# Second attention: keys and queries stacked by transfers, value matmuls of two key tiles together

### What does this kernel compute?

```python
fused = x @ w_qkv.T + b_qkv
q, k, v = ...   # q: 8 groups x 4 heads x 8 dims, k and v: 8 groups x 8 dims
sim = jnp.einsum('bgrsd,bgtd->bgrst', q, k) / math.sqrt(HEAD_DIM)
attn = jax.nn.softmax(sim, axis=-1)
out = jnp.einsum('bgrst,bgtd->bgrsd', attn, v)
return out.transpose(0, 3, 1, 2, 4).reshape(Bx, Sx, MODEL_DIM) @ w_out.T + b_out
```

### Which lines change?

- The selector matmuls, their constants and the two copies of their results go. SyncE's queue copies instead, for each unit, the stacked rows from one tile to another in the on-chip memory: four transfers of 24 rows for the keys (one for each head) and one of 96 rows for the queries. For that, the high parts of queries and keys are written twice, side by side with the low part. GpSimd's four multiplications a unit, which masked the keys for each head, go; the rows of the stacks that stay constant are written once at the start.
- The rows of a stack are ordered anew: 96 rows of parts, then two rows of maxima for each head.
- The value matmuls of two key tiles are issued together: in slot 9 for the first two, in slot 1 of the next stage for the last two (before: in slots 8 and 12, and 0 and 2 of the next stage). There are four tiles of exponentials (before: two).
- The projections of the next batch all stand in slot 13 of three stages, in the order queries, keys and values, queries.
- Three of the first four loads of the second mixture's weights wait for the last value matmul (before: for the last stack).

```diff
-        qc_hi, qc_lo = tr(KH, S), tr(KH, S)
-        kc_hi, kc_lo = tr(S), tr(S)
+        qc, kc = tr(KH, 3, S), tr(3, S)
         qs = [tr(S) for _ in range(2)]
-        qm = [tr(S) for _ in range(2)]
         km = [tr(R, S) for _ in range(4)]
-        mz = tr(QT, R, 32)
+        mz = tr(QT, P)
+        qm_both = place("qm", on1 + 4104, [P, 2, S], f32r)
+        qm = [qm_both[:, n, :] for n in range(2)]
         kv = tf(S)
         va = tf(QT, NG, 32)
-        pt = [tf(R, S) for _ in range(2)]
+        pt = [tf(R, S) for _ in range(2)] + [place(f"pt{n + 2}", c, [P, R, S]) for n, c in enumerate((aw1 + 2 * AW1 + 1024, xt1 + 8192))]
...
+            never = QT * R
             if s == NG + 1:
-
-                return {"maxima": 1, "values": 4, "stack_k": 6, "stack_q": 9, "outputs": 14, "project": QT * R}
-            if following and s in (NG - 3, NG - 2):
-                return {"maxima": 1, "stack_k": 5, "stack_q": 9, "outputs": 11, "project": 13}
-            return {"maxima": 1, "stack_k": 5, "stack_q": 9, "outputs": 14, "project": QT * R}
+                return {"maxima": 1, "project": never, "values": 4, "outputs": 14}
+            if following and NG - 3 <= s < NG:
+                return {"maxima": 1, "project": 13, "values": never, "outputs": 11}
+            return {"maxima": 1, "project": never, "values": never, "outputs": 14}
...
+            def stack_keys(u):
+                b, g = u // NG, u % NG
+                if g == 0:
+                    sp.wait_ge(b_lo, 3 * b + (2 if b else 1))
+                if u:
+                    sp.wait_ge(b_kd, u * R * 16)
+                if u < 4:
+                    sp.wait_ge(b_km, u + 3)
+                else:
+                    sp.wait_ge(b_st, 2 * QT * (u - 3))
+                for r in range(R):
+                    sp.dma_start(km[u % 4][24 * r:24 * r + 24, r, :].bitcast(f32),
+                                 kc[g * HD:(g + 1) * HD].bitcast(f32)).then_inc(b_kd, 16)
+
+            def stack_queries(u):
+                b, g = u // NG, u % NG
+                if g % 4 == 0:
+                    sp.wait_ge(b_lo, 3 * b + (3 if g else 1 if b else 2))
+                if u:
+                    sp.wait_ge(b_qd, u * 16)
+                if u >= 2:
+                    sp.wait_ge(b_qm, u - 1)
+                else:
+                    sp.wait_ge(b_km, u + 1)
+                sp.dma_start(qs[u % 2][0:24 * R, :].bitcast(f32),
+                             qc[g % 4 * 32:g % 4 * 32 + 32, g // 4].bitcast(f32)).then_inc(b_qd, 16)
+
+            for u in range(B * NG):
+                stack_keys(u)
+                stack_queries(u)
...
+                if n == 1:
+                    sp.wait_ge(b_pv, 2 * B * NG)
...
-            def key_copies(b, g):
-                pool.wait_ge(b_ks, b * NG + (g + 1))
-                for r in range(R):
-                    ins = nc.gpsimd.tensor_tensor(km[g % 4][:, r, :], ks, head_rows[:, r:r + 1].broadcast_to([P, S]),
-                                                  ALU.mult)
-                ins.then_inc(b_km, 1)
+            for n in range(2):
+                nc.gpsimd.memset(qs[n].bitcast(u32), 0).then_inc(b_km, 1)
+            for n in range(4):
+                nc.gpsimd.tensor_tensor(km[n], zero[:, 0:1].unsqueeze(2).broadcast_to([P, R, S]),
+                                        max_rows.unsqueeze(2).broadcast_to([P, R, S]), ALU.add).then_inc(b_km, 1)
...
-            def stack_q(g):
-                nc.tensor.matmul(psum[:, 0, :], selq[:, 0, g % 4, :], qc_hi[:, g % NG // 4, :], start=True, stop=False)
-                nc.tensor.matmul(psum[:, 0, :], selq[:, 1, g % 4, :], qc_lo[:, g % NG // 4, :],
-                                 start=False, stop=True).then_inc(b_sq, 1)
-
-            def stack_k(g):
-                nc.tensor.matmul(psum[:, 0, :], selk[:, 0, g % NG, :], kc_hi[:], start=True, stop=False)
-                nc.tensor.matmul(psum[:, 0, :], selk[:, 1, g % NG, :], kc_lo[:],
-                                 start=False, stop=True).then_inc(b_sk, 1)
...
-            def values(b, g, t):
-
-                pe.wait_ge(b_ex, b * (2 * NQ) + ((g * QT + t) * 2 + 2))
-                if t == 0 and g >= 1:
+            def values(b, g, h):
+
+                pe.wait_ge(b_ex, b * (2 * NQ) + (g * 2 * QT + 4 * h + 4))
+                if h == 0 and g >= 1:
                     pe.wait_ge(b_ot, b * NG + g)
-                if t == 0 and g % NG == 0:
+                if h == 0 and g % NG == 0:
                     pe.wait_ge(b_va, b + (g // NG + 1))
-                for r in range(R):
-                    ins = nc.tensor.matmul(psum[32 * r:32 * r + 32, 7, :], va[:, t, g % NG, :], pt[t % 2][:, r, :],
-                                           start=(t == 0), stop=(t == QT - 1), tile_position=(0, 32 * r))
+                for t in (2 * h, 2 * h + 1):
+                    for r in range(R):
+                        ins = nc.tensor.matmul(psum[32 * r:32 * r + 32, 7, :], va[:, t, g % NG, :], pt[t][:, r, :],
+                                               start=(t == 0), stop=(t == QT - 1), tile_position=(0, 32 * r))
                 ins.then_inc(b_pv, 1)
...
-            VALUED = (8, 12)
+            VALUED = 9
...
                         if front:
-                            pe.wait_ge(b_km, b * NG + (s + 1))
+                            pe.wait_ge(b_kd, b * (NG * R * 16) + (s + 1) * R * 16)
+                            pe.wait_ge(b_qd, b * (NG * 16) + (s + 1) * 16)
                     if front:
                         scores(b, s, i)
-                    if i in (0, 2) and s >= 2:
-                        values(b, s - 2, QT - 2 + i // 2)
                     if i == turn["maxima"] and back:
                         if s == 2:
                             pe.wait_ge(b_on, b * NG + 1)
-                        if s <= 2:
-                            pe.wait_ge(b_qs, b * NG + (s + 1))
-                        elif not last and s in (NG - 2, NG - 1):
+                        if not last and s in (NG - 2, NG - 1, NG):
                             pe.wait_ge(b_lo, b * 3 + (s - (NG - 2) + 4))
-                        else:
+                        elif s >= 3:
                             pe.wait_ge(b_on, b * NG + (s - 1))
                         maxima_t(b, s - 1)
+                    if i == 1 and s >= 2:
+                        values(b, s - 2, 1)
                     if i == TRANSPOSED[0] and back:
                         pe.wait_ge(b_qm, b * NG + s)
                     if back:
                         if i in TRANSPOSED:
                             scores_t(b, s - 1, TRANSPOSED.index(i))
-                        if i in VALUED:
-                            values(b, s - 1, VALUED.index(i))
-                    projects = following and NG - 3 <= s < NG
-                    if i == turn["project"] and projects:
-                        if s < NG - 1:
-
-                            pe.wait_ge(b_on, b * NG + s)
-                        project(s - (NG - 3), b + 1, psum[:, 0, :])
+                        if i == VALUED:
+                            values(b, s - 1, 0)
+                    if i == turn["project"]:
+                        pe.wait_ge(b_on, b * NG + s)
+                        project((0, 2, 1)[s - (NG - 3)], b + 1, psum[:, 0, :])
...
-                    if i == turn["stack_k"] and stacks:
...
-            def stack_q(b, g):
-                act.wait_ge(b_sq, b * NG + (g + 1))
-                copy(qs[g % 2], psum[:, 0, :]).then_inc(b_qs, 1)
-
-            def stack_k(b, g):
-                act.wait_ge(b_sk, b * NG + (g + 1))
-                if g >= 1:
-                    act.wait_ge(b_km, b * NG + g)
-                nc.scalar.activation(ks, psum[:, 0, :], ACT.Identity, bias=kone).then_inc(b_ks, 1)
...
-                            if g * QT + t >= 2:
-                                act.wait_ge(b_pv, b * (NG * QT) + (g * QT + t - 1))
-                            nc.scalar.activation(pt[t % 2][:, 2 * h:2 * h + 2, :], psum[:, 3 + 2 * h:5 + 2 * h, :],
+                            if g >= 1 and t % 2 == 0:
+                                act.wait_ge(b_pv, b * (NG * 2) + (2 * g + t // 2 - 1))
+                            nc.scalar.activation(pt[t][:, 2 * h:2 * h + 2, :], psum[:, 3 + 2 * h:5 + 2 * h, :],
                                                  ACT.Exp, scale=float(HD) ** -0.5).then_inc(b_ex, 1)
...
-            copy(awr[1][:, 2 * AW1:2 * AW1 + NSELQ + NSELK], raw_sel[:]).then_inc(s_wh, 1)
```

More of the change, by code:

```diff
@@ L33 @@
 AW1 = KH * (H + 2 * NG * HD) + KH * H + KH * (E1 + 1)
-NSELQ = 2 * 4 * P
-NSELK = 2 * NG * P
 NJ = T // P
@@ L41, with program @@
 BF = 6 + 3 + 2 * E1 + 2 * H
-def program(nc, x_in, aw0_in, aw1_in, sel_in, ws0_in, moe0_in, moe1_in, pad_in, const_in, bias_in, out):
+def program(nc, x_in, aw0_in, aw1_in, ws0_in, moe0_in, moe1_in, pad_in, const_in, bias_in, out):
     f32, f32r = mybir.dt.float32, mybir.dt.float32r
@@ L84, in program @@
```

(148 more changed lines are left out.)

11 lines of the change are left out of this document (1 added, 10 removed).

### What did one profiled run look like?

One profiled execution on the slowest core, in us unless ns is written; L12 is line 12 of the kernel. 1 busy time (PEld: TensorE's weight loads), 2 busy tenths in 40 slices (PEclk: granted clock), 3 DMA queues, 4 the chain that ended last, 5 costly groups with the idle time before them and its releaser, 6 DMA issues.

```text
span 1199.6 us, 18666 instructions
## 1 busy us (share of the span) xinstructions
PE 1038.4 (87%) x5872; PEld 765.5 (64%) x5872; DVE 767.4 (64%) x1557; ACT 626.4 (52%) x960; POOL 512.8 (43%) x469
## 2 busy tenths in 40 slices
PE   4898998389999415899999999999999985999996
PEld 3676886379999314555555555555555464888885
DVE  6586554355555185898798878887888743344436
ACT  6224544565555224476666666666666663444431
POOL 3301777784544472422223435543442143433341
PEclk9899999799999757999999999999999997999997
DMA  6861223555444450000000000000000134233252
GB/s 226 322 260 52 99 97 113 194 160 154 127 135 127 170 215 1 1 1 1 1 1 9 32 14 28 35 26 18 26 27 2 53 96 128 76 106 107 85 208 113
DMA packets 41597, 109.37 MB, mean 91 GB/s; under 512 B 6232, under 2 KB 23384, under 8 KB 40856
## 3 DMA queue, kind: packets, MB, share of 16 engines
q1 hardware_dynamic: 28560, 71.79, 17.7%
q0 software_dynamic: 11808, 32.37, 7.3%
q10 hardware_dynamic: 1152, 4.19, 0.9%
HBM read 73.87 MB, written 52.42 MB: 105 GB/s over the span
## 4 chain that ended last, share of the span: by engine, by line
PE 64%; issue 11%; DVE 10%; POOL 9%; DMA 3%; ACT 3%; DVEq 0%; ACTq 0%; SPq 0%; POOLq 0%
PE psum L794 12%; PE psum L815 10%; PE psum L803 9%; POOL xg L424 5%; PE psum L597 4%; PE psum L599 4%; PE psum L598 4%; DVE work_f L1656 2%; PE psum L583 2%; PE psum L608 2%; DVE x L1508 2%; PE psum L511 2%; PE psum L512 2%; PE psum L513 2%; DMA stage<-in_moe 1%
## 5 line engine op out<-in xcount | busy, mean ns | idle before, releaser
L1656 DVE TENSOR_REDUCE work_f<-psum 128x1 f32<-128x512 f32 x512 | 348.2, 689 | 73.7 <-PE psum L794 70.2
L1177 ACT ACTIVATE work_f<-psum 128x1024 f32<-128x1024 f32 x256 | 251.9, 1027 | 60.4 <-PE psum L803 58.7
L478 POOL TENSOR_TENSOR work_r<-work_f,const 128x512 fp32r<-128x512 f32 x128 | 129.1, 1039 | 281.6 <-ACT work_f L1155 281.6
L794 PE MATMUL psum<-work_r 128*128 128x512 f32 x512 | 221.4, 440 | 10.1 <-DVE work_f L1656 6.1
L431 POOL DMA_INDIRECT yk<-yb,dest x134 | 128.8, 961 | 151.6 <-ACT yb L1034 124.7
L794 PEld LDWEIGHTS psum<-work_r 128*128 128x128 f32 x512 | 96.3, 189 | 141.9 <-DVE work_f L1656 116.5
L803 PE MATMUL psum<-work_r 128*128 128x512 f32 x512 | 163.1, 400 | 0.8 <-ACT work_f L1177 0.8
L815 PE MATMUL psum<-work_f 128*32 128x512 f32 x1024 | 136.6, 605 | 0.1
L424 POOL DMA_INDIRECT xg<-xn,slot x112 | 108.7, 970 | 31.8 <-issue 29.8
L597 PE MATMUL psum<-wexp,xbh 128*128 x268 | 103.9, 388 | 19.0 <-POOL wexp L500 12.2
L803 PEld LDWEIGHTS psum<-work_r 128*128 128x128 f32 x512 | 95.2, 190 | 23.5 <-ACT work_f L1177 5.7
(11 more groups left out here) (217 smaller groups left out, 2200.9 us busy)
## 6 DMA issues: line engine op xcount, KB each, us to landing
xb<-xg SPq DMA_DIRECT2D x67, 258.0 KB
xg<-in_pad SPq DMA_DIRECT2D x1, 10320.0 KB
yg<-yk SPq DMA_DIRECT2D x20, 512.0 KB, 9.3
stage<-in_moe SPq DMA_DIRECT2D x16, 608.0 KB, 4.9
xg<-in_pad SPq DMA_DIRECT2D x1, 7224.0 KB
stage<-in_moe SPq DMA_DIRECT2D x16, 384.0 KB, 3.5
yg<-yk ACTq DMA_DIRECT2D x8, 512.0 KB, 14.0
yk<-yb,dest POOLq DMA_INDIRECT x134, 2.4
```

The source lines that it names most:

```text
L478: ins = nc.gpsimd.tensor_tensor(km[g % 4][:, r, :], ks, head_rows[:, r:r + 1].broadcast_to([P, S]), ALU.mult)
L794: nc.tensor.matmul(psum[:, 1 + i % 2, :], qs[g % 2][:, t * P:(t + 1) * P], km[g % 4][:, r, :], start=True, stop=True).then_inc(b_sn, 1)
L1177: nc.scalar.activation(pt[t % 2][:, 2 * h:2 * h + 2, :], psum[:, 3 + 2 * h:5 + 2 * h, :], ACT.Exp, scale=float(HD) ** -0.5).then_inc(b_ex, 1)
L1656: v.reduce_max(mx[:, s % 2, i:i + 1], psum[:, 1 + i % 2, :], AX.X).then_inc(b_mx, 1)
```

### How long did it take before?

| what | value |
|---|---|
| time, median of 3 runs | 1196.29 us (1196.19 to 1200.38) |
| profiled execution, own time / span | 1201.43 us / 1199.6 us |
| TensorE busy in the span | 1038.4 us (87%) |
| VectorE busy | 767.4 us (64%) |
| ScalarE busy | 626.4 us (52%) |
| GpSimd busy | 512.8 us (43%) |

### What happened to the run time?

The kernel now needs 3.6% more time.

| | before | after |
|---|---|---|
| time, median | 1201.42 us (1196.19 to 1202.85) | 1243.17 us (1240.89 to 1248.33) |
| ratio, 95% interval | | 1.0359 [1.0339, 1.038] |
| span of the profiled execution | 1199.6 us | 1242.9 us |

The account below looks back on a forecast made before the run. The prediction took VectorE and TensorE to alternate in setting the second attention's pace. 31 units x 1.8 us = 56 us, less about 4 us of start-up, made +52 us: 1248 us, range 1212 to 1272.

Parts of the forecast that it names:

- VectorE sets the pace in score slots, TensorE in value blocks.: Second attention: the two engines alternate in setting the pace; sixteen reductions of 0.688 us take VectorE 11.0 of 14.08 us a unit.
- Idle time of VectorE grows from 1.2 to 3.1 us a unit, a unit by 1.8 us.: Second attention: joined value blocks leave VectorE idle longer, a unit reaching about 15.9 us; 31 units x 1.8 us = 56 us.
- The gaps behind the joined blocks: VectorE's idle time after each joined value block: about 1.1 us at slot 1 and about 2.0 us at slot 9.
- The 0.52 us of idle time at 714.92 us: Kernel before: a value block of 1.06 us was said to leave VectorE idle for 0.52 us, with only two banks filled.
- The block in slot 9 starts late for the fourth exponential.: The joined block at slot 9 also needs the fourth exponential, which takes 1.03 us, so it starts some 0.7 us late.
- No wait for the transfers.: Second attention: the transfers run units ahead, so no wait for them was expected.
- The removal of the stacking matmuls gives little.: Four matmuls a unit, at most 1.6 us of TensorE, stood where VectorE set the pace, so removing them gives little.
- Start-up about 4 us shorter.: Kernel start: without selector loading and ScalarE's copies, about 4 us were to be saved.

### Why was the prediction right?

**The cause.** The change makes the kernel 3.6% slower (ratio 1.0359 [1.0339, 1.038]) because the value matmuls of two key tiles are issued in one go. VectorE takes the maxima from two PSUM banks of scores; during a joined block of 1.92 us on TensorE it finishes what is left in them and waits for the next scores. Two runs show this from both sides. With the stacking by transfers kept and the blocks separated again, the kernel took 1189.0 us; with only the blocks joined and the selector matmuls kept, it took 1262.08 us. In the table a plain unit is one without a projection in it, and "transfers" stands for the transfers with all the rest of the change.

| | blocks of one tile | blocks of two tiles |
|---|---|---|
| selector matmuls | 1201 us, plain unit 14.02 us | 1262 us, plain unit 16.03 us |
| transfers | 1189 us, plain unit 13.86 us | 1243 us, plain unit 15.33 us |

Joining costs 54 to 61 us; the transfers with the rest of the change save 12 to 19 us. The change is the sum of the two.

The records show why joining costs, although TensorE gets through two tiles sooner. From the start of a block to VectorE's next reduction it is 1.53 us with one tile and 2.40 us with two. What VectorE still has to do at the start covers as much of that. It covers 1.5 and 1.3 us for the single blocks in slots 0 and 2, where VectorE also adds the maxima and normalises, and 0.8 us for those in slots 8 and 12. Joined, the work left covers the time once instead of twice: 1.1 us in slot 1, and 0.23 us in slot 9, where VectorE works on while the block waits for the exponential.

**"VectorE sets the pace in score slots, TensorE in value blocks."** Right in what was drawn from it, but in the score slots the two are nearly level. In the kernel before, a slot with a score and two other matmuls takes TensorE 0.70 us, with no gap in it:

```profile
903.97 0.39 PE L794 MATMUL psum<-work_r 128*128 128x512 f32 x1
904.20 0.40 PE L785 MATMUL psum<-work_r,aw 128*128 128x512 f32 x1
904.43 0.39 PE L786 MATMUL psum<-work_r,aw 128*128 128x512 f32 x1
904.67 0.40 PE L794 MATMUL psum<-work_r 128*128 128x512 f32 x1
```

VectorE's reductions, where scores lie ready, follow each other at 0.66 us. So TensorE sets the pace there, and VectorE stands 0.04 us behind it. It fits this that four matmuls fewer a unit, 0.93 us of TensorE at 0.23 us each, gave back only 0.16 us of a plain unit (14.02 to 13.86 us, with the blocks separate).

**"Idle time of VectorE grows from 1.2 to 3.1 us a unit, a unit by 1.8 us."** The mechanism was right, the size of this term was off: a plain unit grew by 1.31 us (14.02 to 15.33), and the attention as a whole by 41.5 us, where the forecast had 31 x 1.8 = 56. The growth of the idle time itself was close: 1.74 us measured (1.83 to 3.57), 1.9 forecast, of which the sum took 1.8. What the forecast left out is that VectorE catches up: its busy time in a unit fell from 12.18 to 11.78 us, because its reductions, kept at TensorE's 0.70 us before, follow each other at 0.66 us when scores lie ready. The gaps behind the joined blocks were forecast as 1.1 and 2.0 us and measured 1.30 and 2.16 us.

The idle time before came from a misread line. The 0.52 us of idle time at 714.92 us, which the forecast put down to the value block that starts at 714.81 us, was ended by a score issued at 714.49 us, ahead of that block. The block's own gap is the next one, 0.73 us:

```profile
714.49 0.40 PE L794 MATMUL psum<-work_r 128*128 128x512 f32 x1
715.81 0.72 PE L794 MATMUL psum<-work_r 128*128 128x512 f32 x2
716.34 2.78 DVE L1656 TENSOR_REDUCE work_f<-psum 128x1 f32<-128x512 f32 x4 [0.73 <-PE psum L794]
```

In a plain unit the gaps behind single blocks are 0.22, 0.73 and 0.74 us, 1.69 us together and not 1.2. As the gaps after were under-counted too, by 0.36 us, the two errors nearly cancelled in the growth: that is luck.

**"The block in slot 9 starts late for the fourth exponential."** Right: TensorE waits 0.50 us, forecast 0.7. It is a part of the loss only: with the block joined in slot 1 alone, which has no such wait, a plain unit took 14.73 us, 0.87 us more than with separate blocks, and the kernel 1218.89 us against 1189.0. With the block joined in slot 9 alone, the unit took 14.38 us and the kernel 1216.14 us; there the growth of 0.52 us is as long as the wait, so the wait may be most of it. That was not tested by itself.

**"No wait for the transfers."** Right within the attention: between 500 and 960 us none of TensorE's waits is for a transfer. The one wait for a transfer is at its start, 3.2 us ahead of the first scores (478.94 us).

**"The removal of the stacking matmuls gives little."** Right for separate blocks: 0.16 us in a plain unit, some 5 us in 31 units. The kernel as a whole gained 12 us; the rest is mostly at the starts and ends of batches (the unit that took 18.10 us takes 16.54), where the change also reorders the projections, and no run tells the two apart. Too strong for joined blocks (19 us): there the stack of queries stands between the block and the next scores, when VectorE is already idle (2.73 us instead of 2.16).

**"Start-up about 4 us shorter."** Wrong in sign. The first scores came 7.6 us later, 6 us of it by GpSimd's four fills of the constant rows, 14.27 us in all: they run while VectorE works out the last batch's normalisation, and three operations on 128x4 values take 3.5 us each, as long as one fill (14.27 / 4 = 3.57 us). With the fills moved behind them, the operations took 0.16 to 0.17 us, the stretch from the third batch's normalising to the first scores 16.6 us instead of 22.9, and the kernel 1234.62 us, 8.6 us less than with the change as it is. Ahead of that stretch, five kernels with the same code differ by up to 5 us (the third batch's normalisation begins at 449.84 to 454.94 us), so neither the other 1.6 us nor the 4 us that were to be saved can be read there; in the stretch itself nothing was saved (16.6 us against 16.9 before). The forecast had counted the loading and copying that goes and not what GpSimd's new work stands beside.

**Luck in the total.** The forecast was 52 us more and the result 42 us more. Three misses cancelled in part: the attention's growth was over-sized by 14.5 us (56 against 41.5), the start under-sized by 11.6 us (-4 against +7.6), and the part after the attention, for which nothing was forecast, came out 5.8 us shorter. That 1248 us lies so near to 1243.17 us is also because the kernel before, 1196.29 us when the forecast was made, had a median of 1201.42 us over all its runs.

**What stays open.** The time after the last value block was 5.8 us shorter in the profiled execution after. It goes with the transfers and the rest of the change, not with the blocks: it was 225.2 to 226.9 us in all five kernels that have them, 231.3 and 230.6 us in the two with selector matmuls. Which piece of the change it is was not tested. That four exponential tiles matter was not tested by itself; the joined blocks ran with two as well.

### What carries over to other kernels?

When two engines hand work over through two buffers, the longest uninterrupted piece of other work on the producer counts, and not only its total. The consumer's idle time is the time from the start of that piece to the consumer's next work, less what the consumer still has to do at the start. Two separate pieces are covered twice by such work, a joined one only once, so joining them to save switching can cost more than it saves: here 2 x 1.53 us became 2.40 us, and a unit still grew. Before taking work from the busiest engine, look how far the next engine stands behind it in those slots; here 0.93 us of TensorE's time in a unit was worth 0.16 us. New work on an engine with time to spare can hold up another engine, as the fills did at the start.

### What did the runs show of the hardware?

A GpSimd operation that reads on-chip memory can hold up a tiny VectorE operation for its full length: 128x4 operations of 0.16 us took 3.5 us beside fills of 3.57 us. The Trainium skill, "SBUF — State Buffer", section "Who interferes with whom", says that a VectorE instruction with two SBUF inputs contends with a GpSimd instruction that reads SBUF, that tensor_scalar can do so too in a two-port mode, and that an instruction with at most one SBUF input outside these modes does not. The trace agrees: two of the three slow operations are tensor_tensor and the third is tensor_scalar, while the subtraction of the low parts, which has one of its two inputs in PSUM, ran during the same fills in 1.29 us for two (458.62 us), as it did before (457.01 us, also 1.29 us).

The transfer inside the on-chip memory of the first unit's queries (192 KB) took 3.58 us from its issue (475.23 us) until the first scores were released, and TensorE waited for it. Between 500 and 960 us TensorE waited for none.
